# An edge softmax's chunk chain spread over eight half groups for seven

## What was changed

The gather, the weighing and the adding up come 8 steps behind the scores for 7. The chunk's maximum scan moves from the step after its last scores to the one after that; carries move one step too, to stand between scores and weighing; differences stay in the third step of a chunk, but at its end, behind the carries of the same chunk, and wait for the gather of the same step. The products and ACT functions around them move by one step.

```diff
@@ -67,7 +67,7 @@
     CH = 4
     CS = CH * HG
     NCH = NHF // CH
-    LAG = 7
+    LAG = 8
     SHIFT = 3
     U = 2 * KP
     TURNS = NHF // U
@@ -892,18 +892,18 @@
                 known = isinstance(i, int)
                 if not known or 0 <= i - LAG < NHF:
                     sum_keys(i - LAG, (c - LAG) % U)
-                if c % CH == 3 and (not known or i >= 7 and i - 7 < NHF):
-                    kk = m * (U // CH) + (c - 7) // CH
+                if c % CH == 0 and (not known or i >= 8 and i - 8 < NHF):
+                    kk = m * (U // CH) + (c - 8) // CH
                     act.wait_ge(sem("ex_T"), kk + 1)
                     if not known or i > LAG:
                         act.wait_ge(sem("agg_ps"), i - LAG)
-                    s0 = (c - 7) % KP * HG
+                    s0 = (c - 8) % KP * HG
                     act.activation(ring[:, s0 * SL:(s0 + CS) * SL].rearrange("p (s a) -> p s a", a=SL)[:, :, 2 * D:SL],
                                    PS_EX.rearrange("p (h s) -> p s h", h=H), ACT.Copy).then_inc(sem("a_made"), 1)
                 if not known or i >= LAG + 1:
                     new_windows(i - (LAG + 1))
-                if c % CH == 2 and (not known or i >= 6 and i - 6 < NHF):
-                    kk = m * (U // CH) + (c - 6) // CH
+                if c % CH == 3 and (not known or i >= 7 and i - 7 < NHF):
+                    kk = m * (U // CH) + (c - 7) // CH
                     act.wait_ge(sem("open_diff"), kk + 1)
                     act.activation(open_m[:, 0:H], open_m[:, 0:H], ACT.Exp).then_inc(sem("open_ex"), 1)
                     act.wait_ge(sem("diff_made"), kk + 1)
@@ -1239,7 +1239,7 @@
                     pe.wait_ge(sem("acc_copied"), i - LAG)
                 if known and i == LAG:
                     pe.wait_ge(sem("a_made"), 1)
-                if c % CH == 3 and (not known or 0 <= i - LAG < NHF):
+                if c % CH == 0 and (not known or 0 <= i - LAG < NHF):
                     pe.wait_ge(sem("open_f"), k(LAG) + 1)
                 if c % CH == 3 and (not known or i < NHF):
                     pe.wait_ge(sem("alpha_made"), i + 1)
@@ -1247,20 +1247,20 @@
                         pe.wait_ge(sem("diff_made"), k(3))
                     pe.sem_inc(sem("begun"), 1)
                     pe.transpose(PS_AL[0:CS * H, :], alpha[c // CH % 2][:, :], ident[:, :]).then_inc(sem("al_T"), 1)
-                if c % CH == 0 and (not known or i >= 4 and i - 4 < NHF):
-                    pe.wait_ge(sem("seg_max"), k(4) + 1)
+                if c % CH == 1 and (not known or i >= 5 and i - 5 < NHF):
+                    pe.wait_ge(sem("seg_max"), k(5) + 1)
                     pe.sem_inc(sem("begun"), 1)
                     pe.matmul(PS_END[:, 0:CS * H], segF[:, P - 1:P], ident[0:CS * H, 0:CS * H], start=True, stop=True)
                     pe.matmul(PS_END[:, CS * H:2 * CS * H], segB[:, 0:1], ident[0:CS * H, 0:CS * H], start=True, stop=True).then_inc(sem("ends_T"), 1)
-                if c % CH == 1 and (not known or i >= 5 and i - 5 < NHF):
-                    pe.wait_ge(sem("carry_made"), k(5) + 1)
+                if c % CH == 2 and (not known or i >= 6 and i - 6 < NHF):
+                    pe.wait_ge(sem("carry_made"), k(6) + 1)
                     pe.sem_inc(sem("begun"), 1)
                     for a in range(2):
                         last = pe.matmul(PS_CAR[0:CS * H, a:a + 1], carry[:, a * CS * H:(a + 1) * CS * H], ones_row[:, 0:1], start=True, stop=True)
                     last.then_inc(sem("carry_T"), 1)
-                if c % CH == 2 and (not known or i >= 6 and i - 6 < NHF):
-                    pe.wait_ge(sem("open_ex"), k(6) + 1)
-                    pe.wait_ge(sem("ex_made"), k(6) + 1)
+                if c % CH == 3 and (not known or i >= 7 and i - 7 < NHF):
+                    pe.wait_ge(sem("open_ex"), k(7) + 1)
+                    pe.wait_ge(sem("ex_made"), k(7) + 1)
                     pe.sem_inc(sem("begun"), 1)
                     pe.matmul(PS_OPEN, ones_row[:, :], open_m[:, 0:H], start=True, stop=True).then_inc(sem("open_T"), 1)
                     pe.transpose(PS_EX, segD[:, :], ident[0:CS * H, 0:CS * H]).then_inc(sem("ex_T"), 1)
@@ -1737,31 +1737,34 @@
                     products(i, c, m)
                     scores(i, c, k(0))
                 ch = lambda d: (c - d) % U // CH
+                if c % CH == 0 and (not known or 0 <= i - LAG < NHF):
+                    sums_seen(i)
+                    open_factor(k(LAG))
+                if c % CH == 1 and (not known or i >= 5 and i - 5 < NHF):
+                    sums_seen(i)
+                    seen = (m + (c - 5) // U) * (U // CH // 2 * 112) + (ch(5) // 2 * 112 + 112)
+                    go, _ = chained("schain", k(5) * 10 - 2 if k(5) else 0)
+                    segment_max(k(5), ch(5) % 2, seen, go)
                 if c % CH == 2 and (not known or i >= 6 and i - 6 < NHF):
                     sums_seen(i)
-                    go, _ = chained("schain", k(6) * 10 + 5)
-                    differences(k(6), ch(6) % 2, go)
+                    go, _ = chained("schain", k(6) * 10 + 1)
+                    carries(k(6), ch(6) % 2, go)
                 if not known or 0 <= i - LAG < NHF:
                     if (c - LAG) % CH == 0:
                         dve.wait_ge(sem("a_made"), k(LAG) + 1)
                     weigh(i - LAG, (c - LAG) % U)
                 if not known or i - LAG - 1 >= 0:
-                    go, _ = chained("schain", k(LAG + 1) * 10 + 8)
+                    go, _ = chained("schain", k(LAG + 1) * 10 + (9 if k(LAG + 1) < NCH - 1 else 8))
                     add_up(i - (LAG + 1), (c - LAG - 1) % U, go)
-                if c % CH == 0 and (not known or i >= 4 and i - 4 < NHF):
-                    seen = (m + (c - 4) // U) * (U // CH // 2 * 112) + (ch(4) // 2 * 112 + 112)
-                    go, _ = chained("schain", 0 if known and i == 4 else k(4) * 10)
-                    segment_max(k(4), ch(4) % 2, seen, go)
-                if c % CH == 1 and (not known or i >= 5 and i - 5 < NHF):
-                    go, _ = chained("schain", k(5) * 10 + 1)
-                    carries(k(5), ch(5) % 2, go)
-                if c % CH == 3 and (not known or 0 <= i - LAG < NHF):
-                    open_factor(k(LAG))
                 g, p = dense(c, m)
                 if not known or 0 <= g < NG:
                     mix(g, p, TG)
                 elif g == NG:
                     mix(g, p, 1)
+                if c % CH == 2 and (not known or i >= 6 and i - 6 < NHF):
+                    sums_seen(i + 1)
+                    go, _ = chained("schain", k(6) * 10 + 5)
+                    differences(k(6), ch(6) % 2, go)
             dve.wait_ge(sem("acc_zero"), 4)
             row_one_hots(0, 0, 0)
             for i in range(LAST):
```

## The computation

```python
alpha = jnp.sum(q[dst] * k[src], axis=-1) / jnp.sqrt(jnp.float32(C))
amax = jax.ops.segment_max(alpha, dst, num_segments=N)
amax = jnp.where(jnp.isfinite(amax), amax, 0.0)
a = jnp.exp(alpha - amax[dst])
denom = jax.ops.segment_sum(a, dst, num_segments=N) + 1e-16
wv = jax.ops.segment_sum(a[:, :, None] * v[src], dst, num_segments=N)
out = wv / denom[:, :, None]
```

## Where the time went without the edit

| what | value |
| --- | --- |
| median time of 3 runs | 2891.15 us (2887.81 to 2891.51) |
| profiled execution: time, span | 2903.91 us, 2902.2 us |
| mean granted TensorE clock | 0.938 |
| PE busy | 2515.2 us (87%) |
| PE weight loads busy | 2179.1 us (75%) |
| DVE busy | 2247.5 us (77%) |
| ACT busy | 1528.1 us (53%) |
| POOL busy | 931.0 us (32%) |

### One profiled run, no edit

One profiled execution on the slowest core, in us unless ns is written; L12 is line 12 of the kernel. 1 busy time (PEld: TensorE's weight loads), 2 busy tenths in 40 slices (PEclk: granted clock), 3 DMA queues, 4 the chain that ended last, 5 costly groups with the idle time before them and its releaser, 6 DMA issues.

```text
span 2902.2 us, 49176 instructions
## 1 busy us (share of the span) xinstructions
PE 2515.2 (87%) x15602; PEld 2179.1 (75%) x15602; DVE 2247.5 (77%) x4455; ACT 1528.1 (53%) x3157; POOL 931.0 (32%) x891
## 2 busy tenths in 40 slices
PE   3388996498898998988988989866999999999999
PEld 2266774376777776777767767646999999999999
DVE  8697553488899899989898898857777777777775
ACT  0411110155655566565556556545666666666665
POOL 0230003365666666666666666600000000000000
PEclk9698996699999999999999999977999999999999
DMA  5210445366666666666666666630000000000000
GB/s 162 67 54 21 137 140 173 115 182 194 190 189 198 196 196 198 194 202 189 193 199 184 192 199 193 187 109 5 16 16 16 16 16 16 16 16 16 16 14 10
DMA packets 190060, 336.55 MB, mean 116 GB/s; under 512 B 31472, under 2 KB 129040, under 8 KB 189798
## 3 DMA queue, kind: packets, MB, share of 16 engines
q0 software_dynamic: 67104, 219.09, 25.3%
q1 hardware_dynamic: 116410, 108.13, 12.3%
q10 hardware_dynamic: 6316, 6.40, 0.8%
HBM read 293.83 MB, written 40.48 MB: 115 GB/s over the span
## 4 chain that ended last, share of the span: by engine, by line
PE 60%; DVE 12%; issue 7%; another core or an unknown queue 2%; ACT 1%; DVEq 1%; ACTq 0%
PE ps L1328 20%; PE ps L1224 10%; PE ps L1338 10%; PE ps L1213 8%; PE ps L1191 3%; DVE ring L1662 3%; PE ps L1184 3%; DVE ring L1715 2%; PE ps L1169 1%; DVE nodes L1729 1%; PE ps L1219 1%; DVE alpha L1668 1%; PE ps L1299 1%; DVE segB L1705 1%
## 5 line engine op out<-in xcount | busy, mean ns | idle before, releaser
L780 POOL DMA_INDIRECT ring<-kv_rows,idx x832 | 878.2, 1055 | 835.6 <-DMA idx<-src_cols 303.6
L1328 PE MATMUL ps<-f_split,e_up 128*128 128x256 f32 (+1 forms) x3200 | 591.6, 285 | 3.4 <-DVEq L1890 2.5
L956 ACT ACTIVATE f_more<-ps,e_rest 128x256 f32<-128x256 f32 (+1 forms) x800 | 401.9, 552 | 257.5 <-PE ps L1328 256.0
L1213 PE MATMUL ps<-nodes,ohT 128*128 x1664 | 421.4, 398 | 116.8 <-issue 79.3
L1328 PEld LDWEIGHTS ps<-f_split,e_up 128*128 128x128 f32 x3200 | 497.7, 192 | 7.6 <-DVEq L1890 2.8
L1213 PEld LDWEIGHTS ps<-nodes,ohT 128*128 128x128 f32 x1664 | 322.6, 199 | 193.2 <-issue 145.1
L1224 PE MATMUL ps<-ring 128*128 128x260 f32 x1664 | 453.2, 419 | 0.0
L1328 PE MATMUL ps<-f_split,e_low 128*128 128x256 f32 (+1 forms) x1600 | 452.4, 283 | 0.0
L1850 DVE TENSOR_TENSOR f_split<-f_more,f_split 128x512 fp32r<-128x512 f32 (+1 forms) x400 | 272.6, 682 | 203.5 <-ACT f_split L961 196.5
L1224 PEld LDWEIGHTS ps<-ring 128*128 128x128 f32 x1664 | 321.8, 204 | 45.2
L888 ACT ACTIVATE nodes<-ps 128x780 f32 x208 | 170.8, 821 | 271.1 <-PE ps L1224 245.4
(11 more groups left out here) (323 smaller groups left out, 3557.8 us busy)
## 6 DMA issues: line engine op xcount, KB each, us to landing
relq<-rel_rows SPq DMA_DIRECT2D x208, 128.0 KB
ring<-kv_rows,idx POOLq DMA_INDIRECT x832
kv_rows<-work SPq DMA_DIRECT2D x49, 256.0 KB, 2.0
xn_rows<-nodes SPq DMA_DIRECT2D x1, 6272.0 KB, 20.5
sx_rows<-work SPq DMA_DIRECT2D x49, 128.0 KB, 1.8
nodes<-in_x_dram ACTq DMA_DIRECT2D x4, 1536.0 KB
work<-in_x_dram SPq DMA_DIRECT2D x48, 128.0 KB, 2.1
m_xn<-xn_rows SPq DMA_DIRECT2D x24, 256.0 KB
```

The lines of the kernel that those rows point to most:

```text
L780: pool.indirect_dma_start(out=kvh(c)[:, g, 0:2 * D], out_offset=None, in_=kvD, in_offset=bass.IndirectOffsetOnAxis(ap=idx[c // KP][:, s:s ...
L956: ins = act.activation(f_whole[l][:, m * T2 * P:m * T2 * P + n * P], bank(2 * l + e % 2, m * T2 * P, m * T2 * P + n * P), ACT.Relu, bias=e ...
L1213: last = pe.matmul(ps[:, 2048 + D * g:2048 + D * (g + 1)], ohT[c % 2][:, g * P:(g + 1) * P], nodes[:, ds(win[g] * AC + HG * AC, D)], start ...
L1328: last = pe.matmul(bank(2 * l + e % 2, m * T2 * P, m * T2 * P + n * P), e_parts[l][w][:, e, i, m * P:(m + 1) * P], src_[a][:, i * T2 * P:i ...
```

## Measured

The kernel now needs 8.6% more time.

With the change the kernel takes 3136.5 us (median of 8 runs, 3130.28 to 3142.29) for 2887.84 us of the kernel before (8 runs): a ratio of 1.086, 95% interval 1.084 to 1.0879. It is 8.6% slower.

The account below looks back on a forecast made before the run. DVE and PE, taking turns, were held to bound the edge pass. 2 x 3.5 - 0.7 = 6.3 us over 25 rounds gave 157, plus 3 of drain, taken as 150 for overlap: 3040 us, range 2975 to 3100.

Parts of the forecast that it names:

- Where the edge pass is bound: Edge pass: DVE and PE take turns setting the pace, DVE from the mixer's projection to the next gather, PE otherwise; round 52.7 us.
- the loss is PE's idle time behind the gather: Third step of a chunk: after the gather PE idles for differences, one-hots and products, once per chunk, twice a round.
- The size of the stall: PE's idle after the gather: differences about 1.55, one-hots 0.49, products 1.21, about 3.5 us with handoffs, twice a round.
- The gain of 0.7 us a round: DVE-bound stretch of a round: the maximum scan leaves the first step, gaining about 0.7 us count.
- the net 6.3 us a round: Edge pass round: two stalls of 3.5 us less the 0.7 us gain, 6.3 us lost.
- The sum: Edge pass: 6.3 us over 25 rounds is 157 us, drain adds 3, taken as 150.
- 3 for the drain: Edge pass: one more half group of drain adds 3 us.
- some of the stalls should overlap with waits that existed: Edge pass: some stalls were expected to coincide with existing waits, so the loss was taken as 150 us.
- The other side: Edge pass: PE's 54.2 us waits vanish, differences hide behind the gather; about 50 us go, 2840 us; chance of faster 0.07.

## Review

### Why the prediction had the direction right and the size wrong

The change made the kernel slower, 3136.5 us for 2887.8, a ratio of 1.086 (1.084 to 1.0879). The main cause: in the third step of each chunk DVE waits for PE's gather, makes the differences, the one-hots and the products, and only then may PE start its next spread product. Moving the differences alone one step on, behind the products and scores, and leaving the lag of 8, the scan and the carries as changed, brought the time to 2868.4 us (ratio 0.991). Of the 233 us between the two profiled executions, 162 are PE standing idle and 71 are PE busy for longer with the same products, at the lower clock. The points of the prediction:

- Where the edge pass is bound, and that the loss is PE's idle time behind the gather, once per chunk: right. PE's idle time ahead of the spread product rose from 53.8 to 184.0 us in 1200 us of the pass, released by DVE's products.
- The size of the stall, two of about 3.5 us a round of eight half groups: one was 3.4 us and the other about 4.6, so 8.0 a round for 7.0. The gain of 0.7 us a round set against it was small as well: PE's other waits fell by 8.0 - 6.5 = 1.5 us. Both were off by about 1 us and cancel, so that the net 6.3 us a round is near the 6.5 of idle time by some luck.
- The sum, 6.3 us a round and 157 us in all, with 3 for the drain, taken as 150 because some of the stalls should overlap with waits that existed: this is the step that failed. It holds for the idle time alone (162 us) and took PE's products at their old durations, a term of nothing where 71 us were measured. After a wait of 4.9 us the granted clock was 0.50, the spread product took 3.78 us for 1.89 and the mixer's projection 3.10, and DVE, which needs that projection, waited 4.12 us. So the round became 9.4 us longer, 6.5 of them idle and 2.9 busy, and not 6.3. With products of zeros put into the wait, the mean clock in the pass rose from 0.93 to 0.98, PE's own products took 79 us less in the whole execution and the kernel gained 76 us, though it did more work. Without that share the time would have been about 3136.5 - 76 = 3060 us, an estimate, inside the range of 2975 to 3100. The trace of the kernel before already showed such falls: the mean clock is 0.97 in the same stretch, and at 1200 us a wait of 2.26 us is followed by a gather of 2.75 us for 2.00 and a spread product of 2.87 for 1.89.
- The other side, that the carries' place would remove PE's waits ahead of the ends' products and hide the differences behind the gather: the waits did not vanish (1.7 us a round for 2.2), and the differences did not run beside the gather, as they wait for its end. The rest of the change costs nothing: with the differences alone moved one step on, the kernel is faster than the one before by 0.9% (0.9878 to 0.9942).

The other parts of the change cost little. The kernel before with only the lag raised to 8 took 2900.0 us (1.0031, 1.001 to 1.0052): about one half group of drain, by estimate, and waits of DVE's products for gathered rows of 27.9 for 14.0 us in 1200. With the differences one step on, but the wait for the gather kept where the change had put it, the kernel took 3008.3 us (1.0399). Counted in this order the wait is worth 4.9% and the differences behind it 4.6%, the fallen clock within both.

The Trainium skill, in "TensorE: Matmul & The Clock Gate", section "What's actually happening", says that the clock is granted at one of two levels by how busy the array has lately been, 1.2 or 2.4 GHz; this trace agrees (0.50 granted in the stretch behind the 4.90 us wait, the same products at 1.89 and 3.78 us). The section "HAM oscillation — how this bites in real kernels" of the same page of the Trainium skill describes a loop whose every turn waits and so starts slow. The round here does so in part: behind the longer of its two waits all 19 spread products of 1200 us were slow, behind the shorter 14 of 19.

Two things stay open. In the third step of a chunk with the mixer's last piece, DVE's copy starts at 1417.64, 1.5 us after the gather's modelled end at 1416.10, and PE's recorded idle time there is 1.1 to 1.5 us longer than in the other such step of a round, in the changed kernel, with the zeros added, and with only the wait kept. With the differences one step on, where PE does not wait there, DVE's copy (1426.18) and ACT's copy of the sums (1426.28) still start 1.3 and 1.4 us after that gather's modelled end (1424.89). So the gather itself seems to end later than the record says, and some of the recorded idle time may be work; why is not shown. And which part of the better order (scan, carries, or the differences in a step without the mixer's wait) gives the 0.9% was not tried.

### What to carry to other kernels

Before an operation is moved to the end of a step on an in-order engine, ask what that engine's next operations release elsewhere: a wait for another engine's last result, put ahead of the work which that engine needs next, turns two engines that overlap into two that take turns. Put such a wait behind the work that the other engine needs next, even if the result comes a little later. Here that took the time from 3136.5 to 2868.4 us. And price a new idle stretch of TensorE with the products behind it at the lower clock, and with whoever waits for those products, not only with the idle time itself.

### What the runs showed of the hardware

Adding 24 products of 128x256 zeros to each wait, 111.3 us of PE work in 1200 us, made the changed kernel 76 us faster, with the mean granted clock at 0.98 for 0.93. So products of zeros help to hold the clock up, though here they did not do so every time: about 2 us of wait were left behind them once a round, and 9 of 20 spread products there were slow (2.42 to 3.24 us), while behind waits of 1.97 us with no zeros, in the kernel with only the wait kept, none of 21 was (1.99 us each). So the length of the last wait alone does not decide it. Behind 21 waits of about 3.1 us in that kernel 15 spread products were slow and 6 were not.

The clock can also fall after the wait is over. In the changed kernel a wait of 3.39 us ended at 1452.88 us. The granted clock was 1.00 in the wait and in the first 1.4 us of products behind it, and 0.50 from 1454.30 on, so that the spread product took 2.41 us and the next 8 products, which had no wait ahead of them, 3.19 for 1.89. Ahead of the product that started at 1420.99, behind 4.90 us of wait, it had fallen before the wait ended (1.00 up to 1420.0, 0.50 from 1420.5).
